# Four-layer graph network on one core: more of layer 0's and layer 2's second weights in two-part form, and five smaller re-orderings

## The chip, the cores and the metric

One core of one Trainium2 chip runs one launch. The metric is the device time of that launch in microseconds (us), the median of several runs.

## The reference, cut to what matters

128 nodes with 768 features pass four graph layers; each adds its result to x and normalises the sum. Layers 0 and 2 are pairs of attention convolutions over 2048 edges plus self-loops, layer 1 is a message network with typed nodes, layer 3 a relational convolution twice.

```python
def gat_conv(x, src, dst, W, a_src, a_dst, b, heads, out_ch):
    h = (x @ W).reshape(n, heads, out_ch)
    e = leaky_relu((h * a_src).sum(-1)[src] + (h * a_dst).sum(-1)[dst], 0.2)
    alpha = softmax of e over the edges with one dst
    return segment_sum(h[src] * alpha, dst).reshape(n, heads * out_ch) + b
# layer 0: 8 heads of 768, elu, then one head of 768 (W2 is 6144 x 768)
# layer 2: 4 heads of 512, elu, then one head of 768 (W2 is 2048 x 768)
# layer 3: three relations, xr = x @ W[r] (768 x 768), heads = 4, elu, then heads = 1
x = layernorm(x + layer(x))
```

## The kernel before, in words

Every engine has its own queue, written out by hand and kept in step by semaphores; nothing is reordered at run time. An instruction that waits holds up all that stands behind it in its queue.

**Weights.** All large weights come through one ring, `raw`, of eight slots (RAW, line 34). A chunk is three (in layer 2's W2 two) row blocks of 128 by 768 columns, 1152 KB. SP's queue issues them in one fixed order (line 384 on): for layer 0 `L0W1[i, a]` (a = 0, 1) and, two heads later, `L0W2[i - 2, a]`. Between the chunks it issues smaller loads: the rows a_src and a_dst of head g, copied to all partitions (`load_arow`, line 363), 384 KB each. Rows 1, 2 and 3 (SPREAD, line 285) come as one partition each and POOL copies them to all partitions (line 1941).

**Two ways to multiply.** `dense` (line 463) multiplies float32 weights straight from the ring: 12 instructions for one chunk against both halves of 384 columns (two per product). `split_half` (line 488) takes one half chunk in two parts: ACT copies it rounded to float32r (`hi`, line 1092), DVE subtracts that from the original (`lo`, line 1448), and TensorE makes three single products per row block, x_hi w_hi, x_hi w_lo, x_lo w_hi: 18 instructions for a chunk. SPLIT (line 103) lists the half chunks in this form, in order; four slots (PARTS, line 36) hold their parts, so `hi` of entry k waits for TensorE's last use of entry k - 4. `dense` counts `used` when it frees a ring slot; a split chunk frees it with its second half.

**Layer 0, one head g (lines 705 to 712).** TensorE runs W1[g, 0] and W1[g, 1] (split from head 2's first chunk on), between them `turn` (transposes the attention weights of g - 1, so it needs DVE's `weights`), then `aggregate_T(g - 1)`, then W2[g - 2, 0], `spread(g)` (needs DVE's first `dots`), W2[g - 2, 1]. W2 is `dense` for all heads. DVE's part of a head (line 1657 on): four `lo`, `dots(g)`, `elu_in(g - 1)` (adds the bias to the aggregate, then the minimum with 0), `scores(g)`, `elu_end(g - 1)`, `weights(g)`. ACT's part (line 1205 on): `turned_out`, four `hi`, `h_out`, two exponentials. After head 7, W2 of heads 6 and 7 follows (lines 713 to 723, `w2_last`) with the transposes of the edge features, then the last convolution (`final_out`, `dots(G0F)`).

**Layer 1.** Lines 812 to 818: L1M[0] (both halves), `turn_nodes(1)`, then L1M[1], whose left side is the ACT copy of those transposes, then L1M[2] and L1M[3].

**Layer 2, end (lines 924 to 936).** W2 of heads 0 to 3, all float32, the last one half by half (`w2_last`, line 608), then `gat_final`. In the meantime ACT and DVE make the two parts of L3W[1, 0, 0] and L3W[1, 0, 1] (lines 1337 and 1813), ahead of the last convolution's `dots` (line 1816).

**Layer 3, second convolution.** The parts of L3W[2, 0, 0]: four `hi` on ACT at line 1390, one `lo` on DVE at line 1852 between the two halves of the elu, the others from line 1858. At the end, ACT copies both halves of the last relation's product (lines 1419 to 1425; the second half waits for DVE's `qk_out`), and then the turned early weights (line 1427), which TensorE's `sum2` (line 1061) waits for.

Of the kernel before, what the change touches and what calls it, by code (L numbers as in the profile page):

```python
# [42 lines left out]
def build(nc, io, out):  # L43
    ctx = ExitStack()
    with ctx:
# [239 lines left out]
        SPREAD = (1, 2, 3)  # L285

        def loads_of(g):

            return sum(1 for u in range(g % 3, g + 1, 3) if u not in SPREAD)

        def vrow(g):

            q = 32 * (g - SPREAD[0])
            return [lay[q:q + 1, 1 + j, :] for j in range(2)]
# [164 lines left out]
        def _(pe):  # L459
# [28 lines left out]
            def split_half(o, n, h, start, stop, late=None):
# [10 lines left out]
                if late:  # L499
                    for j in range(m):  # L500
                        product(xhi, hi_of(k), j, j == 0, False)
                    for j in range(m):
# [1474 lines left out]
```

## Time and profile before

| what | us |
|---|---|
| median of 3 runs (lowest, highest) | 439.05 (438.90, 439.92) |
| the profiled execution, its own time | 441.67 |
| its span, first to last instruction | 439.4 |
| TensorE busy in the span | 414.5 |
| VectorE (DVE) busy | 262.1 |
| ScalarE (ACT) busy | 161.8 |

The span is what the rows below divide; the profiled execution's own time is 2.3 us above its span. A matmul row's time is the stretch of a run of instructions; where PE has no row, it stood still. "idle" in brackets behind a row is the time its engine had nothing running before it, with what ended that.

### The profile page before, as it was taken

What the parts mean: (1) busy time and instruction counts of PE and PEld (TensorE: products, weight loads), DVE (VectorE), ACT (ScalarE), POOL (GpSimd) and SP (SyncE); (2) the same over time, 40 slices, a digit from 0 to 9 for tenths busy, and PEclk for the clock granted to TensorE, in tenths of its full rate; (3) what the DMA queues carried; (4) which work ended last, traced back from release to release, by engine and by line L of the source; (5) the groups of instructions that cost most, each with busy time, mean ns of one, the idle gap of its engine ahead of it and who ended that gap; (6) DMA issues with size and microseconds to landing.
All of it is one profiled execution on the core that took longest, in us unless ns stands there. A gap on an engine that the chain in (4) does not pass through costs nothing.

```text
span 439.4 us, 5594 instructions
## 1 busy us (share of the span) xinstructions
PE 414.5 (94%) x2082; PEld 324.6 (74%) x2082; DVE 262.1 (60%) x559; ACT 161.8 (37%) x232; POOL 16.2 (4%) x25
## 2 busy tenths in 40 slices
PE   6997999999999999999999999998999989988983
PEld 3574778877866766886699989995465679987952
DVE  3977796678343579874254451152685656468755
ACT  2133534424112324641178861101134227374411
POOL 1090000000000000000000000000000000000000
PEclk9998999999999999999999969999999999999999
DMA  8999999999986508999990004494999939400001
GB/s 289 372 400 401 399 395 392 380 388 357 358 283 229 215 1 311 375 401 369 402 344 1 1 0 145 145 312 160 280 344 341 396 119 324 179 1 1 0 0 37
DMA packets 40766, 108.15 MB, mean 246 GB/s; under 512 B 4266, under 2 KB 4887, under 8 KB 40484
## 3 DMA queue, kind: packets, MB, share of 16 engines
q1 hardware_dynamic: 40308, 107.78, 67.1%
q8 instruction: 16, 0.26, 0.2%
q10 hardware_dynamic: 432, 0.02, 0.1%
q14 instruction: 10, 0.08, 0.1%
HBM read 107.40 MB, written 0.39 MB: 245 GB/s over the span
## 4 chain that ended last, share of the span: by engine, by line
PE 63%; issue 20%; DVE 8%; DMA 3%; ACT 2%; SPq 2%; POOL 0%; POOLq 0%; DVEq 0%; ACTq 0%
PE AC L483 14%; PE HP L497 6%; PE HP L483 5%; PE AC L770 5%; DMA raw<-L_gnn_W_dram 3%; PE AC L619 3%; PE TP L592 3%; PE SB L896 2%; PE AC L850 2%; PE HP L880 2%; PE TP L880 2%; PE SB L483 2%; PE TP L841 2%; PE AC L759 2%; PE AC L497 1%
## 5 line engine op out<-in xcount | busy, mean ns | idle before, releaser
L1452 DVE TENSOR_TENSOR parts<-raw,parts 128x1152 fp32r<-128x1152 f32 x46 | 61.4, 1377 | 21.7 <-ACT parts L1101 21.3
L483 PE MATMUL AC<-raw,elT 128*128 128x384 f32 x216 | 74.3, 495 | 0.0
L497 PE MATMUL HP<-parts 128*128 128x384 f32 x306 | 58.2, 343 | 1.7 <-DVE parts L1452 1.4
L483 PEld LDWEIGHTS AC<-raw,elT 128*128 128x128 f32 x216 | 40.4, 194 | 25.2 <-issue 2.2
L497 PEld LDWEIGHTS HP<-parts 128*128 128x128 f32 x306 | 52.8, 188 | 4.2 <-DVE parts L1452 2.0
L1101 ACT ACTIVATE parts<-raw 128x1152 fp32r<-128x1152 f32 x46 | 51.1, 1157 | 7.1 <-PE HP L497 5.1
L483 PE MATMUL HP<-raw,xT 128*128 128x384 f32 (+1 forms) x108 | 41.8, 534 | 0.3 <-ACT xT L1090 0.3
L483 PEld LDWEIGHTS HP<-raw,xT 128*128 128x128 f32 x108 | 19.7, 190 | 16.2 <-issue 9.1
L1483 DVE CUSTOM_DVE_ANT_0 tmp<-Hs,G 128x768 f32<-128x768 f32 (+1 forms) x24 | 22.1, 923 | 13.4 <-ACT Hs L1139 12.8
L1159 ACT ACTIVATE tmp<-tmp 128x768 f32<-128x768 f32 (+1 forms) x12 | 9.3, 772 | 47.3 <-DVE tmp L1517 47.3
L1757 DVE TENSOR_TENSOR parts<-tmp,parts 128x768 fp32r<-128x768 f32 x16 | 15.3, 958 | 18.0 <-ACT parts L1292 18.0
L770 PE MATMUL AC<-raw,lay 128*128 128x384 f32 x72 | 24.0, 486 | 0.0
L1511 DVE TENSOR_TENSOR tmp<-TP,biasT 128x384 f32<-128x384 f32 (+1 forms) x24 | 12.3, 512 | 12.8 <-PE TP L592 12.2
L770 PEld LDWEIGHTS AC<-raw,lay 128*128 128x128 f32 x72 | 13.5, 190 | 8.2
L1139 ACT ACTIVATE Hs<-HP 128x768 f32<-128x768 f32 (+1 forms) x12 | 8.9, 739 | 23.8 <-PE HP L483 10.5
L1723 DVE TENSOR_TENSOR parts<-raw,parts 128x1152 fp32r<-128x1152 f32 x12 | 15.9, 1353 | 2.0 <-ACT parts L1263 2.0
L524 PEld LDWEIGHTS SB<-ident,ones 128*128 128x128 f32 x134 | 16.1, 192 | 1.1
L592 PEld LDWEIGHTS TP<-att,Hs 128*128 128x128 f32 x128 | 15.8, 192 | 1.1 <-ACT att L1120 0.3
L524 PE MATMUL SB<-ident,ones 128*128 128x128 f32 x134 | 16.4, 275 | 0.0
L592 PE MATMUL TP<-att,Hs 128*128 128x128 f32 x128 | 16.2, 275 | 0.0
L850 PE MATMUL AC<-parts 128*128 128x384 f32 x64 | 13.9, 338 | 0.4 <-DVE parts L1757 0.4
L1922 POOL TENSOR_TENSOR mv<-mv,neghalf 128x1 f32<-128x1 f32 x5 | 2.8, 561 | 305.0 <-DVE mv L1535 305.0
(261 smaller groups left out, 647.5 us busy)
## 6 DMA issues: line engine op xcount, KB each, us to landing
raw<-L_gnn_W_dram SPq DMA_DIRECT2D x42, 1152.0 KB, 11.0
raw<-L_gnn_W_type_dram SPq DMA_DIRECT2D x12, 1152.0 KB, 6.6
raw<-L_gnn_W_dram SPq DMA_DIRECT2D x16, 768.0 KB, 6.1
raw<-L_gnn_msg_W_dram SPq DMA_DIRECT2D x6, 1152.0 KB, 16.3
raw<-L_gnn_agg_W_dram SPq DMA_DIRECT2D x4, 1152.0 KB, 11.2
G<-L_gnn_a_src_dram SPq DMA_DIRECT2D x7, 384.0 KB, 9.0
G<-L_gnn_a_dst_dram SPq DMA_DIRECT2D x7, 384.0 KB, 11.3
raw<-L_gnn_W_dram SPq DMA_DIRECT2D x6, 384.0 KB, 6.5
```

Of the source, the lines that this page charges most:

```text
L483: last = pe.matmul(o, left(kt), w[:, j, a:b], start=start and j == 0, stop=stop and j == k - 1)
L497: return pe.matmul(o, x[:, kt * P:(kt + 1) * P], w[:, j, :], start=start and first, stop=stop and final)
L524: pe.matmul(bank[:, 0:P], ones[:, :], ident[:, :], start=True, stop=True)
L592: last = pe.matmul(block_of(TP, k), hbuf(g)[:, k * P:(k + 1) * P], wtT, start=True, stop=True)
L770: last = pe.matmul(o, x[:, c:c + P], half(w[:, j, :], h), start=False, stop=stop and j == 2)
L850: last = pe.matmul(AC[:, h, 0:HALF], ohe[:, s, :], half(el[:, 2 * (s % 2) + m, :], h), start=s == 0 and m == 0, stop=s == ET - 1 and m == 1)
L880: last = pe.matmul(block_of(pair, c), w_of(n)[:, kt % 3, c * P:(c + 1) * P], right[:, kt * P:(kt + 1) * P], start=kt == 0, stop=kt == KT - 1)
L1101: act.activation(hi_of(k), half_of(k), ACT.Copy).then_inc(ev("hi_made"), 1)
L1452: dve.tensor_tensor(lo_of(k), half_of(k), hi_of(k).bitcast(F32), ALU.subtract).then_inc(ev("lo_made"), 1)
L1483: ins = dve.tensor_tensor_reduce(junk[:, 0:c], hbuf(g), arow(g)[j], 1.0, 0.0, ALU.mult, ALU.add, dot_of(g, j))
L1723: dve.tensor_tensor(type_slot(k, 1), half_3(w_of(L1T[t, a]), h), type_slot(k, 0).bitcast(F32), ALU.subtract)\
L1757: dve.tensor_tensor(el[:, 2 * (t % 2) + 1, :], tmp[:, t % 2, :], el[:, 2 * (t % 2), :].bitcast(F32), ALU.subtract)\
```

## The change

1. Layer 0: W2 of heads 2 to 5 gets its first chunk, W2 of heads 6 and 7 both chunks, in two-part form (eight chunks). The left side is split too: ACT rounds the elu's halves (`elu_hi`), DVE takes the rest (`elu_lo`).
2. Layer 0, heads 0 to 6: the bias of the aggregate is added on ACT, six blocks of 128 columns (`z_out`), in place of DVE's `elu_in`; DVE keeps the minimum (`zmin`).
3. Rows a_src and a_dst of heads 1 to 3 are loaded like the others, straight to all partitions; POOL's copies go.
4. Layer 1: `turn_nodes(1)` stands between the two halves of L1M[0].
5. Layer 2: W2 of heads 2 and 3 (four chunks of two blocks) in two-part form. Of L3W[1, 0, 0] one `lo` stands ahead of the last convolution's `dots`, the other behind `weights`; both of L3W[1, 0, 1] behind `x_lo(4)`.
6. Layer 3: both parts of L3W[2, 0, 0] are made earlier, before the elu; the copy of the last relation's second half stands behind that of the early weights.

SP and TensorE, with the order of the two-part chunks first:

```diff
-        SPLIT += [(L0W1[i, a], h) for i in range(FIRST + 1, H0) for a in range(2) for h in range(2)]
+        for i in range(FIRST + 1, H0):
+            SPLIT += [(L0W1[i, a], h) for a in range(2) for h in range(2)]
+            if i - LAG >= W2FIRST:
+                SPLIT += [(L0W2[i - LAG, 0], h) for h in range(2)]
+        SPLIT += [(L0W2[H0 - 2, a], h) for a in range(2) for h in range(2)]
+        SPLIT += [(L0W2[H0 - 1, a], h) for h in range(2) for a in range(2)]
         SPLIT += [(L1D["out_W", a], h) for h in range(2) for a in range(2)]
+        SPLIT += [(L2W2[2, a], h) for a in range(2) for h in range(2)]
+        SPLIT += [(L2W2[3, a], h) for h in range(2) for a in range(2)]
...
-                for g in range(4, G0F + 1):
+                for g in range(3, G0F + 1):
                     if n == L0W1[g - 3, 1] + RAW + 2:
...
-                if n in (2, 3, 4):
-                    load_arow(n - 1)
+                for g in (1, 2):
+                    if n == 3 * g + 2:
+                        load_arow(g)
...
+            def w2_half(g, a, h, n):
+
+                pe.wait_ge(ev("elu_lo"), elu_parts(g, a))
+                split_half(AC[:, h, 0:HALF], n, h, False, g == H0 - 1 and a == 1, ehi, elo)
...
             turn(H0 - 1)
-            w2(H0 - 2, 0, L0W2[H0 - 2, 0], False, False)
+            g = H0 - 2
+            w2_half(g, 0, 0, L0W2[g, 0])
             aggregate_T(H0 - 1)
-            w2(H0 - 2, 1, L0W2[H0 - 2, 1], False, False)
+            w2_half(g, 0, 1, L0W2[g, 0])
+            w2(g, 1, L0W2[g, 1], False, False)
...
-                dense(halves(HP), left_h, L1M[a], range(3 * a, 3 * a + 3), a == 0, a == 1)
-                if a == 0:
-                    turn_nodes(1)
+                dense(halves(HP), left_h, L1M[a], range(3 * a, 3 * a + 3), a == 0, a == 1,
+                      between=(lambda: turn_nodes(1)) if a == 0 else None)
...
+            for i, h, a in [(2, h, a) for a in range(2) for h in range(2)] + [(3, h, a) for h in range(2) for a in range(2)]:
+                pe.wait_ge(ev("elu2_lo"), i - 1)
+                split_half(AC[:, h, 0:HALF], L2W2[i, a], h, False, i == 3 and a == 1, *elu2_parts(i))
```

ACT, layer 0, then the end of layer 2 and of layer 3:

```diff
+            def z_out(g):
+
+                act.wait_ge(ev("summed"), g + 1)
+                act.wait_ge(ev("elu"), g)
+                for k in range(KT):
+                    c = g * KT + k
+                    ins = act.activation(tmp[:, 0, k * P:(k + 1) * P], block_of(TP, k), ACT.Identity, bias=biasT[:, c:c + 1])
+                ins.then_inc(ev("z"), 1)
...
+            for g in range(3, H0 - 1):
                 turned_out(g - 1)
...
+                if g - LAG >= W2FIRST:
+                    hi_chunk(L0W2[g - LAG, 0])
+                hi(L0W1[g + 1, 0], 0)
                 h_out(g, L0W1[g, 1])
...
+                hi(L0W1[g + 1, 0], 1)
+                z_out(g - 1)
+                hi(L0W1[g + 1, 1], 0)
                 elu_exp(g - 1)
                 expo(g)
...
+                hi(L0W1[g + 1, 1], 1)
+                if g - 1 >= W2FIRST:
+                    elu_hi(g - 1, 0)
...
             expo(g)
             elu_exp(g - 1)
-            turned_out(g)
-            elu_exp(g)
             for a in range(2):
                 for h in range(2):
-                    hi(L3W[1, 0, a], h)
+                    hi(L2W2[2, a], h)
+            turned_out(g)
+            elu2_hi(2)
+            elu_exp(g)
+            hi(L2W2[3, 0], 0)
+            hi(L2W2[3, 1], 0)
+            elu2_hi(3)
+            hi(L2W2[3, 0], 1)
+            hi(L2W2[3, 1], 1)
+            for h in range(2):
+                hi(L3W[1, 0, 0], h)
             final_out(G2F, L2W2[H2 - 1, 1])
...
+                act.wait_ge(ev("xr_half"), 1)
+                act.activation(half(G[:, r, :], 0), HP[:, 0, 0:HALF], ACT.Copy).then_inc(ev("xr_out"), 1)
             act.wait_ge(ev("turned2"), 1)
             act.activation(weight3_T(H3)[:, 0:2 * P], AC[:, 1, 0:2 * P], ACT.Copy).then_inc(ev("turned2_out"), 1)
+
+            act.wait_ge(ev("qk_out"), 5)
+            act.activation(half(G[:, REL - 1, :], 1), HP[:, 1, 0:HALF], ACT.Copy).then_inc(ev("xr_out"), 1)
```

DVE, layer 0 (heads 3 to 6, then the end), the end of layer 2, layer 3:

```diff
+            for g in range(3, H0 - 1):
+                if g - LAG >= W2FIRST:
+                    lo_chunk(L0W2[g - LAG, 0])
+                lo(L0W1[g + 1, 0], 0)
                 dots(g)
...
+                lo(L0W1[g + 1, 0], 1)
                 scores(g)
+                zmin(g - 1)
+                lo(L0W1[g + 1, 1], 0)
+                weights(g)
+                lo(L0W1[g + 1, 1], 1)
                 elu_end(g - 1)
...
+                if g - 1 >= W2FIRST:
+                    elu_lo(g - 1, 0)
...
+            lo_chunk(L0W2[g - 2, 0])
+            dots(g)
+            zmin(g - 1)
+            lo(L0W2[g - 1, 0], 0)
+            elu_end(g - 1)
+            scores(g)
+            elu_lo(g - 1, 0)
+            weights(g)
...
+            lo(L3W[1, 0, 0], 0)
             dots(G2F)
             scores(G2F)
             weights(G2F)
+            lo(L3W[1, 0, 0], 1)
...
-                if h == 0:
-                    lo(L3W[2, 0, 0], 0)
```

## Rows read from the trace of the kernel before

**Rows 1.** Stretches: us, then each engine's busy us, clock share, DMA share, GB/s.

```profile
37.20:64.70 27.50, 27.17 (x115) 19.56 (x116) 22.11 (x36) 12.29 (x15) 0.00 (x0) 0.94 1.03 398
64.70:80.40 15.70, 15.70 (x77) 12.49 (x76) 11.46 (x21) 6.55 (x8) 0.00 (x0) 1.00 0.98 376
...
34.65:37.20 2.55, 0.17 (x2) 0.01 (x1) 2.33 (x9) 1.57 (x3) 0.00 (x0) 1.00 1.03 401
...
38.56:41.97 3.41, 3.41 (x7) 1.72 (x6) 3.21 (x4) 1.38 (x2) 0.00 (x0) 0.50 1.03 402
```

**Rows 2.** The chain that ended last, layer 0: start, us, what.

```profile
51.99 0.33 PE SB L585
...
64.74 3.12 PE HP L497 x18
...
80.40 3.12 PE HP L497 x18
...
142.19 3.87 PE AC L619 x12
```

**Rows 3.** Timeline of DVE in head 4: start, us, line, operation.

```profile
72.09 0.96 DVE L1483 CUSTOM_DVE_ANT_0 tmp<-Hs,G 128x768 f32<-128x768 f32 x1
...
74.09 2.63 DVE L1452 TENSOR_TENSOR parts<-raw,parts 128x1152 fp32r<-128x1152 f32 x2
...
76.63 1.14 DVE L1511 TENSOR_TENSOR tmp<-TP,biasT 128x384 f32<-128x384 f32 x2
...
78.40 0.35 DVE L1489 TENSOR_SCALAR att<-SB,alph 128x128 f32<-128x128 f32 x1
...
79.45 0.96 DVE L1526 SCALAR_TENSOR_TENSOR elT<-tmp 128x768 f32<-128x768 f32 x1
...
80.44 0.29 DVE L1495 CUSTOM_DVE_ANT_0 att<-att,cnt 128x128 f32<-128x128 f32 x1
...
80.98 0.28 DVE L1500 TENSOR_SCALAR att<-att,red 128x128 f32<-128x128 f32 x1
```

**Rows 4.** Groups of ACT instructions by line: busy us, mean ns; idle before.

```profile
L1101 ACT ACTIVATE parts<-raw 128x1152 fp32r<-128x1152 f32 x46 | 51.1, 1157 | 7.1 <-PE HP L497 5.1 <-DMA raw<-L_gnn_W_dram 2.0
...
L1258 ACT ACTIVATE parts<-lay 128x384 fp32r<-128x384 f32 x8 | 4.1, 518 | 10.0 <-PE AC L761 6.8 <-DVE lay L1690 3.2
```

**Rows 5.** Timeline of ACT in layer 1: three biased copies of 128 columns.

```profile
273.86 0.88 ACT L1313 ACTIVATE lay<-HP,biasT 128x128 f32<-128x128 f32 x3 [3.77 <-PE HP L880]
```

**Rows 6.** DMA issues by tile: queue, count, KB each, median us to landing.

```profile
G<-L_gnn_a_src_dram SPq DMA_DIRECT2D x7, 384.0 KB, 9.0
```

**Rows 7.** Landing of the chunks issued at 17.42 (L0W1[3, 0]) and 51.69 (L0W1[5, 0]).

```profile
DMA to landing us min/median/max: 18.0/18.0/18.0
...
DMA to landing us min/median/max: 13.1/13.1/13.1
```

**Rows 8.** Timeline at the start: POOL's copies, and DVE's dots(1).

```profile
22.29 8.67 POOL L1941 PARTITION_BROADCAST G<-lay  x6 [19.87 <-DVE att L1500]
...
28.39 1.66 DVE L1483 CUSTOM_DVE_ANT_0 tmp<-Hs,G 128x768 f32<-128x768 f32 x1
```

**Rows 9.** Timeline of layer 1: L1M[1] behind the node transposes.

```profile
207.32 4.14 PE L483 MATMUL HP<-raw,lay 128*128 128x384 f32 x12 [0.58 <-ACT lay L1277]
```

**Rows 10.** The chain that ended last, end of layer 2: W2 of head 3.

```profile
343.16 5.16 PE AC L619 x16
```

**Rows 11.** Timeline behind it: ACT's copy for the dots, DVE's first score.

```profile
345.83 0.49 ACT L1154 ACTIVATE Hs<-AC 128x384 f32<-128x384 f32 x1 [4.09 <-PE AC L619]
...
349.99 0.35 DVE L1489 TENSOR_SCALAR att<-SB,alph 128x128 f32<-128x128 f32 x1 [0.16 <-PE SB L572]
```

**Rows 12.** Timeline of layer 3's second convolution.

```profile
397.79 1.36 DVE L1452 TENSOR_TENSOR parts<-raw,parts 128x1152 fp32r<-128x1152 f32 x1
...
404.59 4.95 PE L497 MATMUL HP<-parts 128*128 128x384 f32 x27 [0.63 <-DVE parts L1452]
...
426.33 1.56 PE L1064 MATMUL TP<-G,elT 128*128 128x384 f32 x4 [1.70 <-ACT elT L1427]
```

More of the change, by code:

```diff
@@ L37 @@
 FIRST = 2
+W2FIRST = 2
 LAG = 2
@@ L283, in arow @@
             return [G[:, 2 * (g % 3) + j, 0:width(g)] for j in range(2)]
-        SPREAD = (1, 2, 3)
         def loads_of(g):
[L289 to L294, printed above, removed]
+            return g // 3 + 1
         def hbuf(g):
@@ L485, in dense, with split_half @@
                         last.then_inc(ev(halves_out), 1)
+                    if between and i == 0:
+                        between()
                 last.then_inc(used, 1)
-            def split_half(o, n, h, start, stop, late=None):
+            def split_half(o, n, h, start, stop, left_hi=xhi, left_lo=xlo, late=None):
                 k = SPLIT.index((n, h))
@@ L1154, in final_out, with elu_hi @@
                     act.activation(half(hbuf(g), h), AC[:, h, 0:HALF], ACT.Copy).then_inc(ev("final_out"), 1)
+            def z_out(g):
[5 more added lines that the diff above has]
+                ins.then_inc(ev("z"), 1)
+            def elu_hi(g, a):
+                act.wait_ge(ev("elu"), g + 1)
+                if g > W2FIRST:
+                    if a == 1 and g == H0 - 1 or a == 0:
+                        act.wait_ge(used, L0W2[g - 1, a] + 1)
+                act.activation(half(ehi, a), half(elbuf(g), a), ACT.Copy).then_inc(ev("elu_hi"), 1)
             def elu_exp(g):
@@ L1383, in _ @@
                 act.activation(half(G[:, 2, :], h), HP[:, h, 0:HALF], ACT.Copy).then_inc(ev("xr_out"), 1)
+                if h == 0:
+                    for i in range(2):
+                        hi(L3W[2, 0, 0], i)
             for h in range(2):
@@ L1388, in _ @@
                 act.activation(half(G[:, 3, :], h), TP[:, h, 0:HALF], ACT.Copy).then_inc(ev("xrT_out"), 1)
-            for a in range(2):
-                for h in range(2):
-                    hi(L3W[2, 0, a], h)
+            for h in range(2):
+                hi(L3W[2, 0, 1], h)
             exp3(0)
@@ L1644, in _ @@
             dots(1)
-            elu_in(0)
+            zmin(0)
             scores(1)
@@ L1650, in _ @@
             lo_chunk(L0W1[3, 0])
-            elu_in(1)
+            zmin(1)
             scores(2)
@@ L1669, in _ @@
                     done(dve.tensor_scalar(eb2[:, :], eb2[:, :], -1.0, None, ALU.mult), "eb2_neg")
-            elu_in(H0 - 1)
-            elu_end(H0 - 1)
+            g = H0 - 1
+            lo_chunk(L0W2[g - 2, 0])
[6 more added lines that the diff above has]
+            weights(g)
+            lo(L0W2[g - 1, 0], 1)
+            elu_lo(g - 1, 1)
+            lo(L0W2[g - 1, 1], 0)
+            count["z"] = g
+            elu_in(g)
+            lo(L0W2[g - 1, 1], 1)
+            lo(L0W2[g, 0], 0)
+            elu_end(g)
+            for a in range(2):
+                elu_lo(g, a)
+            lo(L0W2[g, 1], 0)
+            for a in range(2):
+                lo(L0W2[g, a], 1)
             add_bias("L0_gnn_b2", 0)
@@ L1810, in _ @@
             elu_end(g - 1)
+            for h in range(2):
+                lo(L2W2[2, 0], h)
+            elu2_lo(2)
             elu_in(g)
+            for h in range(2):
+                lo(L2W2[2, 1], h)
             elu_end(g)
-            for a in range(2):
-                for h in range(2):
-                    lo(L3W[1, 0, a], h)
+            lo(L2W2[3, 0], 0)
+            elu2_lo(3)
+            lo(L2W2[3, 1], 0)
+            lo(L2W2[3, 0], 1)
+            lo(L2W2[3, 1], 1)
+            lo(L3W[1, 0, 0], 0)
             dots(G2F)
@@ L1824, in _ @@
             x_lo(4)
+            for h in range(2):
+                lo(L3W[1, 0, 1], h)
             add_bias("L3_gnn_b2", 4)
@@ L1833, in _ @@
             lo(L3W[1, 2, 1], 1)
+            for h in range(2):
+                lo(L3W[2, 0, 0], h)
             scores3(1)
```

130 lines of the change are left out of this document (72 added, 58 removed).

## The prediction, made before the changed kernel was run

> **What bounds the kernel now.** I read the page's busy shares, then the stretches, the chain of waits, the timeline of one head, and the landings of single chunks. In a head of layer 0 TensorE has no gap (15.70 of 15.70 us), DVE is busy for 11.46, and the DMA engines are full as well, at a share of 0.98 to 1.03 and 376 to 398 GB/s [rows 1]. The chain runs through TensorE: from one head's first chunk to the next one's it is 80.40 - 64.74 = 15.66 us; a float32 chunk takes 3.87, a two-part one 3.12 [rows 2]. So a chunk that changes form gives 0.75, or 0.70 with the changeover between the forms, as long as ACT and DVE have its parts ready and its bytes are there. DVE and DMA have little room, so I follow those two queues and not TensorE alone. Layer 0's W2 ends at 142.19 + 3.87 = 146.06. What is gained there is passed on whole: SP's next large loads wait for layer 1's edge weights, which follow that end.
>
> **Layer 0, start.** POOL's six copies run from 22.29 to 30.96; beside them DVE's first dot of head 1 takes 1.66 us, against 0.96 later [rows 8, 3]. The weights of head 1 come late by it: between 34.65 and 37.20 TensorE works 0.17 of 2.55 us, a stand of 2.4, and then from 38.56 runs 3.41 us at a granted clock of 0.50, the 1.2 GHz level, which loses half of that, 1.7 [rows 1]. The copies are now loads. SP issues six loads either way; a row is now two of 384 KB [rows 6], 0.79 MB, at 398 GB/s [rows 1] 1.98 us; all that stands behind it on SP's one queue lands later by 2.0 after the first row, 4.0 after the second, 5.9 after the third.
> Row 1 stands three chunks (1.18 MB, 2.96 each) ahead of W1[3, 0], which landed at 17.42 + 18.0 = 35.4 [rows 7]: it lands at 35.4 - 8.9 + 2.0 = 28.5, so dots(1) starts as now, but at 2.00 for its pair (72.09 to 74.09), then the minimum 0.6, scores 1.05, elu_end 0.99, weights 0.82 [rows 3]: done at 34.0, before TensorE gets there at 34.65. That stall goes, 2.4 + 1.7.
> Late next is row 2, behind W1[3, 0]: 35.4 + 4.0 = 39.4. DVE waits for it from 34 on. From there: dots 2.00, two `lo` at 1.27 (74.09 to 76.63), minimum 0.6, scores 1.05 [rows 3], an exponential 0.4 (an estimate, from elu_end's and the weights' starts), one `hi` 1.16 [rows 4], `lo` 1.36, elu_end 0.99, weights 0.82: 10.9, so turn(2) at 50.2. TensorE, no longer held at turn(1), stands ready at about 47.5 (from 34.8: two float32 chunks, an aggregate of 1.3, 0.6 for the spread and its wait, a two-part chunk of 3.12). A stand of 2.7 replaces that of 2.4, and head 3's turn comes 51.99 - 50.2 = 1.8 us sooner [rows 2]. If this stand too is followed by a slow stretch, 1.7 of it goes back; most returns in heads 4 to 6, where TensorE then waits less for what comes next.
>
> **Layer 0, heads 4 to 6.** TensorE's head is 15.66 - 0.70 = 14.96. DVE's head: six `lo` 7.6, dots 2.00, scores 1.05, minimum 0.6, weights 0.82, elu_end 0.99, in all 13.1 [rows 3]; the two additions of elu_in (1.14) have gone to ACT, as six biased copies of 0.88/3, 1.8 [rows 5], covered by DVE's `lo`. But the queues close a circle: elu_end, then on ACT elu_hi 0.52 and turned_out 0.3, the next `hi` 1.16 [rows 4], and only then DVE's next `lo`; with 0.3 behind the exponentials it is 15.35 a head. Bounds for that circle: DVE's 13.1 alone (all of ACT hidden), and 13.1 + 0.52 + 0.3 + 2 x 1.16 + 0.84 = 17.1 if a second `hi` and an elu exponential lie open too; I take 15.35, nearer to the rows' order. It eats some 1 us of lead, 0.4 a head.
> W1[5, 0] landed at 51.69 + 13.1 = 64.8 [rows 7]; now 70.7. Its `hi` stands ahead of h_out(4) (0.8, an estimate from `hi`'s 1.16 for half as much again), DVE's `lo` ends 0.6 after that, so the first dot ends at 70.7 + 1.16 + 0.8 + 0.6 + 1.0 = 74.2. TensorE's mark for head 4 is 64.74 - 1.8 = 62.9, and it wants that dot two W1 chunks, an aggregate and a two-part W2 chunk later, 10.8, at 73.7: a wait of 0.5. Later heads need 4 x 1.18 + 0.79 = 5.5 MB, 13.8 us, less than 14.96, so the lateness shrinks. With 0.35 twice for the circle, head 7's mark is 62.9 + 3 x 14.96 + 1.2 = 109.0 instead of 64.74 + 3 x 15.66 = 111.7: 2.7 gained.
>
> **Layer 0, the tail.** Five chunks give 3.5. Against it: the weights of head 7 now stand behind two `lo`, the minimum, elu_end and elu_lo, and come 1.3 after TensorE is ready; W2[5, 0] waits 0.3 for its first `lo`, W2[7] 0.9 for elu_lo(7) and 0.4 for its second chunk. Left: 0.6. Layer 0 in all: 1.8 + 0.9 + 0.6 = 3.3. For the four waits 0 (parts ready) and twice the sum (5.8) are the ends; the middle is what the queue order gives.
>
> **Layer 1.** L1M[1] stood 0.58 for ACT's copy of the transposes and ran 0.2 longer than 3.87 [rows 9]. Between L1M[0]'s halves the copy lies beside 1.9 us of matmuls: 0.75 gained (0.58 to 0.85).
>
> **Layer 2.** Sixteen float32 instructions of W2 take 5.16 [rows 10], a chunk 2.58; two-part it is 12 x 3.12/18 = 2.08, four chunks give 2.0. ACT's four `hi` stand ahead of turned_out(3) and cost TensorE 0.3, elu2_lo(3) another 0.2: W2 ends 1.5 sooner. The last convolution gains less: final_out, at 345.83 now [rows 11], still has to pass two `hi` of L3W[1, 0, 0] and comes no sooner, and one `lo` of 1.36 stands before dots. By that queue the first score moves from 349.99 [rows 11] to 349.15: 0.85 (0 to 1.5). The `lo` put behind `weights` and x_lo lie beside the aggregate and 3.1 us of products.
>
> **Layer 3.** The `lo` at 397.79 leaves the elu (0.4, as the second half must then wait for its sum), and the wait of 0.63 at 404.59 for the other `lo` goes [rows 12]: 1.05. At 426.33 TensorE stood 1.70 for the copy of the early weights, which had stood behind one that waits for DVE's dots; all that follows hangs on it: 1.65 (1.2 to 1.7).
>
> **Sum.** 3.3 + 0.75 + 0.85 + 1.05 + 1.65 = 7.6 us. The profiled execution took 441.67 (span 439.4, 2.3 around it): 434.1. It stood 2.6 over the median of 439.05, so the median becomes 431.5.
>
> **Rivals.**
> *TensorE keeps the pace.* Parts and bytes are always ready: layer 0 gives 1.8 + 3 x 0.7 + 3.5 = 7.4, in all 11.7: 427.4. Against it, DVE's 13.1 of 14.96 with a circle of 15.35 [rows 3, 4]. Chance 0.12.
> *Layer 0 gives nothing.* A circle of 16.4 costs 1.05 more in each of three heads, or a clock drop stays: 4.3 from the other layers remain, 434.8. That is also the time if the two-part form in layer 0 does nothing because its waits eat it. Chance 0.24.
> *The transfers become the pace, and it gets slower.* The DMA share of 1.03 [rows 1] speaks for it: the 5.9 us of added rows lengthen layer 0 whole, 439.05 - 4.3 + 5.9 = 440.7. It decides once chunks land more than some 11 us later: W1[5, 0] landed at 64.8 and was multiplied by 80.4, 15 us later, of which `hi` and `lo` need 4 [rows 2, 7]. 5.9 is half of that, which speaks against it. Chance 0.06. The Trainium skill, "Perfetto Trace Analysis", section "Identifying the Most-Contended Engine", says to improve the engine with the highest occupancy first; read so, layer 0's transfers come first, this change adds to them, and the result would be this rival's. The lead of the landed chunks over their use does not agree.
> *No difference.* Layer 0 loses 3 to 5 by longer circles and the clock: within 0.3% of 439.05. Chance 0.08.
>
> **How the numbers follow.** The forecast has 0.50. A measurement of this kernel can tell about 0.3% (1.3 us) from no change. Faster is the forecast and the first two rivals: 0.86; same 0.08; slower 0.06. The forecast's own range, from the bounds of the tail and of layer 2, is 429 to 434; to leave out no more than 2 in 10 it reaches to the first two rivals, 427.0 to 436.0.
>
> **What would show it.** Right: no stand at turn(1), one of 2 to 3 us before turn(2) near 50; heads 4 to 6 of 15.0 to 15.6; POOL without work between 6 and 100 us; W2 of layer 0 ending near 142.8; L1M[1] with no idle before it; the first score of layer 2's last convolution some 0.8 sooner against W2's start; no 0.63 and no 1.70 in layer 3. Wrong: heads over 16, or TensorE waiting for landings in every head.

## The result, and the profile after

The changed kernel took 431.79 us (median of 6 runs, 429.38 to 431.99) against 438.63 for the kernel before on the same chip (6 runs): a ratio of 0.9844, with a 95% interval of 0.9816 to 0.9873. A second series, timed beside the orders further below, gave 429.65 against 437.41, 0.9813 (0.9777 to 0.9849). The forecast was 431.5, in a range of 427.0 to 436.0. The runs differ by their mean granted clock: at 0.996 the changed kernel took 429.4 and the kernel before 436.1 to 437.6, at lower clocks they took up to 432.0 and 441.5, so that a median can be off by 2 us.

The profiled execution of the changed kernel took 429.38 us, its span 427.6, 11.8 less than the span before. Not all of that is the change. Before, the granted clock was 0.50 (the 1.2 GHz level) in two stretches, 38.56 to 41.97 [rows 1] and 257 to 264; here in neither. The first lies in layer 0 and cost 1.7 there [rows 1]. The second lies in a part of layer 1 that the change leaves as it was: the products there take 8.12 instead of 10.45, 2.3 of the 11.8. So I compare parts from mark to mark. On the page TensorE is busy for 403.2 us (before 414.5), DVE for 285.1 (262.1), ACT for 200.1 (161.8).

First TensorE in layer 0 (timeline: start, us, engine, line, operation, in brackets the idle time before it and what ended it).

```profile
34.80 0.27 PE L597 MATMUL SB<-ident,att 128*128 128x128 f32 x1
...
50.21 0.33 PE L597 MATMUL SB<-ident,att 128*128 128x128 f32 x1 [2.37 <-DVE att L1583]
...
62.51 3.58 PE L509 MATMUL HP<-parts 128*128 128x384 f32 x18
...
74.04 0.49 PE L587 MATMUL SB<-ident,alph 128*128 128x128 f32 x2 [0.26 <-DVE alph L1566]
...
124.54 0.33 PE L597 MATMUL SB<-ident,att 128*128 128x128 f32 x1 [0.82 <-DVE att L1583]
...
131.12 1.80 PE L509 MATMUL AC<-parts 128*128 128x384 f32 x9 [0.20 <-DVE parts L1538]
...
134.38 3.63 PE L509 MATMUL AC<-parts 128*128 128x384 f32 x18 [0.59 <-DVE parts L1606]
...
138.65 3.37 PE L509 MATMUL AC<-parts 128*128 128x384 f32 x18
```

The stand at turn(1) [rows 1] is gone; turn(2) comes at 50.21 behind one of 2.37. Then the heads, from first chunk to first chunk (stretches: length, busy time of PE, PEld, DVE, ACT, POOL, granted clock, DMA share, GB/s), which answer to the head of [rows 1].

```profile
62.51:77.94 15.43, 15.18 (x83) 13.23 (x82) 12.23 (x22) 9.32 (x16) 0.00 (x0) 1.00 1.03 401
77.94:93.29 15.35, 15.18 (x83) 13.24 (x82) 13.40 (x22) 10.51 (x18) 0.00 (x0) 1.00 1.03 391
93.29:108.35 15.06, 15.06 (x84) 13.24 (x82) 13.31 (x22) 10.51 (x18) 0.00 (x0) 1.00 1.03 394
```

They take 15.43, 15.35 and 15.06, instead of 15.66 each; DVE is busy for up to 13.4 of it, before for 11.46. The chain of waits shows what became the bound in this trace. From head 3's turn on it ran through TensorE alone [rows 2]; now it leaves it (start, us, what):

```profile
24.76 14.45 DMA G<-L_gnn_a_dst_dram
39.33 0.96 DVE tmp L1566
...
62.96 3.12 PE HP L509 x18
...
67.20 18.67 DMA raw<-L_gnn_W_dram
85.90 1.18 ACT parts L1127
...
88.37 0.95 DVE tmp L1566
...
103.43 0.95 DVE tmp L1566
...
138.89 3.12 PE AC L509 x18
```

Row 2's transfer ends at 39.2 and releases head 2's dots; the landing of W1[6, 0] at 85.87 releases the dots of head 5; from there the chain goes through DVE and ACT alone for a head, from dots to dots in 103.43 - 88.37 = 15.06. The last W2 ends at 138.89 + 3.12 = 142.01, before at 146.06 [rows 2]: layer 0 gained 4.05 by these two traces, the 1.7 of the slow stretch among it.

The later layers, TensorE's timeline, with the marks that answer to [rows 9, 10, 12]:

```profile
198.26 2.10 PE L493 MATMUL HP<-raw,lay 128*128 128x384 f32 x6
200.20 0.49 PE L805 MATMUL TP<-ident,tmp 128*128 128x128 f32 x3
200.53 5.97 PE L493 MATMUL HP<-raw,lay 128*128 128x384 f32 x18
...
329.61 4.62 PE L509 MATMUL AC<-parts 128*128 128x384 f32 x24
...
334.40 4.46 PE L509 MATMUL AC<-parts 128*128 128x384 f32 x24 [0.16 <-DVE parts L1925]
...
392.80 6.53 PE L509 MATMUL HP<-parts 128*128 128x384 f32 x36
...
405.40 4.03 PE L493 MATMUL HP<-raw,xT 128*128 128x384 f32 x12
...
414.44 1.56 PE L1090 MATMUL TP<-G,elT 128*128 128x384 f32 x4
```

No wait ahead of L1M[1], none among the 36 products at 392.80, none ahead of 414.44. Against marks: L1M[0] to L1M[2] 8.07, before 8.91 (0.84 gained); start of layer 2's W1 to the last convolution's spread 47.58, before 48.47 (0.89); in layer 3, 0.35 from its first products up to the transposes of the elu, 0.91 from there to the dense chunk (13.73, before 14.64), 1.67 from it to the early weights (9.04, before 10.71). With layer 0 that makes 8.7; with the 2.3 of the clock 11.0 of 11.8. Without the 1.7 of the first slow stretch the change itself is left with 7.0.

### The profile page after: what moved, and what is told of

The parts are those of the page before. It is cut to its first block, busy times and chain, and to the rows that moved or that the text cites. A ratio compares the mean times of both kernels' runs of the same rounds, so it can differ in the third digit from the quotient of the medians.

```text
span 427.6 us, 5865 instructions
## 1 busy us (share of the span) xinstructions
PE 403.2 (94%) x2146; PEld 329.7 (77%) x2146; DVE 285.1 (67%) x579; ACT 200.1 (47%) x308; POOL 7.6 (2%) x19
## 4 chain that ended last, share of the span: by engine, by line
PE 46%; issue 23%; DVE 13%; DMA 10%; ACT 5%; SPq 2%; POOL 0%; POOLq 0%; DVEq 0%; ACTq 0%
PE HP L493 6%; PE AC L796 5%; DMA raw<-L_gnn_W_dram 4%; PE AC L509 4%; DMA G<-L_gnn_a_dst_dram 3%; PE AC L493 3%; DVE parts L1538 3%; PE AC L875 2%; DMA Hs<-L_gnn_agg_b_dram 2%; ACT parts L1127 2%; PE SB L921 2%; PE HP L905 2%; PE TP L905 2%; PE SB L493 2%; PE HP L509 2%
## 5 line engine op out<-in xcount | busy, mean ns | idle before, releaser
L1538 DVE TENSOR_TENSOR parts<-raw,parts 128x1152 fp32r<-128x1152 f32 (+1 forms) x70 | 89.3, 1309 | 18.1 <-ACT parts L1127 17.4
L1127 ACT ACTIVATE parts<-raw 128x1152 fp32r<-128x1152 f32 (+1 forms) x70 | 76.7, 1124 | 17.0 <-DMA raw<-L_gnn_W_dram 10.3
L509 PE MATMUL AC<-parts 128*128 128x384 f32 x228 | 43.1, 341 | 0.9 <-DVE parts L1606 0.6
L493 PE MATMUL AC<-raw,elT 128*128 128x384 f32 x128 | 43.3, 486 | 0.0
L509 PEld LDWEIGHTS AC<-parts 128*128 128x128 f32 x228 | 39.1, 188 | 2.4 <-DVE parts L1606 0.9
L493 PEld LDWEIGHTS AC<-raw,elT 128*128 128x128 f32 x128 | 23.4, 190 | 14.2 <-issue 0.5
L1566 DVE CUSTOM_DVE_ANT_0 tmp<-Hs,G 128x768 f32<-128x768 f32 (+1 forms) x24 | 20.8, 868 | 13.1 <-ACT Hs L1165 6.8
L1838 DVE TENSOR_TENSOR parts<-raw,parts 128x1152 fp32r<-128x1152 f32 x12 | 15.9, 1354 | 2.0 <-ACT parts L1335 2.0
L875 PE MATMUL AC<-parts 128*128 128x384 f32 x64 | 13.9, 338 | 0.4 <-DVE parts L1872 0.4
## 6 DMA issues: line engine op xcount, KB each, us to landing
raw<-L_gnn_W_type_dram SPq DMA_DIRECT2D x12, 1152.0 KB, 11.8
```

What stands on the lines that cost most here:

```text
L493: last = pe.matmul(o, left(kt), w[:, j, a:b], start=start and j == 0, stop=stop and j == k - 1)
L509: return pe.matmul(o, x[:, kt * P:(kt + 1) * P], w[:, j, :], start=start and first, stop=stop and final)
L875: last = pe.matmul(AC[:, h, 0:HALF], ohe[:, s, :], half(el[:, 2 * (s % 2) + m, :], h), start=s == 0 and m == 0, stop=s == ET - 1 and m == 1)
L1127: act.activation(hi_of(k), half_of(k), ACT.Copy).then_inc(ev("hi_made"), 1)
L1538: dve.tensor_tensor(lo_of(k), half_of(k), hi_of(k).bitcast(F32), ALU.subtract).then_inc(ev("lo_made"), 1)
L1566: ins = dve.tensor_tensor_reduce(junk[:, 0:c], hbuf(g), arow(g)[j], 1.0, 0.0, ALU.mult, ALU.add, dot_of(g, j))
```

## The experiments

Twelve runs, each timed beside runs of the kernel before. Ratios are against those; their intervals are some 0.7% wide, 3 us, so that small terms are read from the traces. The first transposition of attention weights (head 0's turn) comes at 24.9 to 25.8 from trace to trace, so layer 0 as a whole is counted from there to the end of its last W2: 141.85 - 25.46 = 116.4 in the changed kernel's trace.

**Layer 0 alone**: layers 1 to 3 as before.

```diff
-        SPLIT += [(L2W2[2, a], h) for a in range(2) for h in range(2)]
-        SPLIT += [(L2W2[3, a], h) for h in range(2) for a in range(2)]
...
```

> Layer 0 as in the changed kernel (parts 1 to 3), layers 1 to 3 as in the kernel before. Theory (every part counts for itself, and layer 0's gain is passed on whole): the changed kernel's trace ends layer 0's W2 4.1 us sooner than the trace of before, so 438.6 - 4.1 = 434.5, between 433.5 and 435.5; by the forecast's own term of 3.3 it would be 435.3. Rival, layer 0 gives nothing and its end is made up for later: 438.6, within 1. Rival, the whole gain is layer 0's: 431.8.

Measured: 433.45 against 437.34, ratio 0.9902 (0.9864 to 0.9940), by that 4.3 less. That layer 0 gives nothing is excluded; 3.3 and 4.1 both lie in the interval. The rival that the whole gain is layer 0's would be the changed kernel's ratio, 0.9844, and lies outside it. In its trace layer 0 takes 140.64 - 25.11 = 115.5, and heads 4 to 6 take 14.92 each, without a wait for a landing, though the code of layer 0 is the changed kernel's.

**Layer 3 alone**: the kernel before with part 6.

```diff
-                if h == 0:
-                    lo(L3W[2, 0, 0], 0)
...
-            lo(L3W[2, 0, 0], 1)
...
+            act.wait_ge(ev("qk_out"), 5)
+            act.activation(half(G[:, REL - 1, :], 1), HP[:, 1, 0:HALF], ACT.Copy).then_inc(ev("xr_out"), 1)
```

> The kernel before with layer 3's two re-orderings alone (part 6). Theory: 0.4 at the elu, 0.63 for the wait on the late part, 1.65 for the copy of the early weights: 2.7 in all, 438.6 - 2.7 = 435.9, between 435.4 and 436.5; in the trace no wait over 0.3 us before the dense L3W[2, 2] and none of 1.70 before sum2. Rival, only the copy at the end counts, as the elu then waits for its sum: 437.0. Rival, nothing: 438.6.

Measured: 435.59 against 437.34, ratio 0.9941 (0.9909 to 0.9972), by that 2.6 less. The rival's 1.6 lies in the interval too; the trace excludes it. TensorE's timeline, first in layer 0, which is the one of the kernel before:

```profile
37.21 0.33 PE L585 MATMUL SB<-ident,att 128*128 128x128 f32 x1 [2.71 <-DVE att L1500]
37.38 4.04 PE L483 MATMUL AC<-raw,elT 128*128 128x384 f32 x12
...
62.61 3.58 PE L497 MATMUL HP<-parts 128*128 128x384 f32 x18
...
396.28 1.18 PE L539 MATMUL TP<-ident,tmp 128*128 128x128 f32 x6 [0.24 <-DVE tmp L1855]
397.41 6.51 PE L497 MATMUL HP<-parts 128*128 128x384 f32 x36
...
410.00 4.03 PE L483 MATMUL HP<-raw,xT 128*128 128x384 f32 x12
...
419.04 1.56 PE L1064 MATMUL TP<-G,elT 128*128 128x384 f32 x4
```

13.72 to the dense chunk and 9.04 behind it, as in the changed kernel: both terms are layer 3's own. The wait of 0.63 [rows 12] was worth 0.92. Its row counts only the time in which nothing ran, and the nine products ahead of it had started to drain: from their start at 402.10 to 404.59 it is 2.49, and nine of 36 products take 6.35 / 4 = 1.59, so 0.90 was lost.

The rows of layer 0 tell something about the start. The stand at turn(1) is there, 2.71, but the clock behind it is 1.00: the first W2 chunk takes 4.04, in the profile before 5.74, and head 4 starts at 62.61, not at 64.28 as there. The changed kernel's head 4 starts at 62.51. At like clock the start has gained 0.1. Layer 0 as a whole takes 144.23 - 24.96 = 119.3 here.

**Rows by POOL again**: part 3 undone.

```diff
+            for g in SPREAD:
+                pool.wait_ge(ev(f"vrow{g}"), 32)
...
+                    pool.partition_broadcast(arow(g)[j], vrow(g)[j]).then_inc(ev("vectors"), 1)
```

> The changed kernel, rows 1 to 3 copied by POOL again (part 3 undone). Theory: head 1's dots take 1.66 us again beside POOL, a stand of 2 to 2.4 comes back at turn(1), and head 3's turn comes some 1.8 later; W1[5, 0] lands 5.9 sooner, near 64.8, which gives back only the 0.4 that heads 4 and 5 now wait for their dots, because DVE and ACT set 15.35 a head: 431.8 + 1.8 - 0.4 = 433.2, between 432.5 and 434.5. Rival, the landings are what sets heads 4 to 6: with the bytes 5.9 us sooner they run at TensorE's 15.0 and the copies cost nothing in all: 431.5 or less.

Measured: 428.74, ratio 0.9789 (0.9750 to 0.9828). The expected 433.2 is out: undoing the row loads costs nothing, and may gain. What it gains is not clear of the noise. Its heads (stretches), its turn(1) and its last W2 (timeline):

```profile
62.55:77.46 14.91, 14.91 (x83) 13.29 (x82) 12.71 (x19) 9.88 (x18) 0.00 (x0) 1.00 1.03 392
77.46:92.38 14.92, 14.92 (x83) 13.29 (x82) 13.18 (x22) 10.27 (x18) 0.00 (x0) 1.00 1.02 397
92.38:107.30 14.92, 14.92 (x83) 13.29 (x82) 13.19 (x22) 10.27 (x18) 0.00 (x0) 1.00 1.03 401
```

```profile
29.40 1.66 DVE L1579 CUSTOM_DVE_ANT_0 tmp<-Hs,G 128x768 f32<-128x768 f32 x1
...
36.63 0.33 PE L607 MATMUL SB<-ident,att 128*128 128x128 f32 x1 [1.15 <-DVE att L1596]
...
137.51 3.37 PE L519 MATMUL AC<-parts 128*128 128x384 f32 x18
```

Beside POOL a dot takes 1.66 again, but the stand at turn(1) is 1.15, not 2.4: the additions of the bias, 1.14 on DVE, have left that way with part 2. Behind it the clock stays at 1.00. Head 4 starts at 62.55, as in the changed kernel at 62.51; its heads run at TensorE's own 14.92, with chunks that land 6 to 7 us sooner, and layer 0 takes 140.72 - 25.61 = 115.1.

**W2 of heads 2 to 5 in float32 again.**

```diff
-W2FIRST = 2
+W2FIRST = 6
```

> The changed kernel with the first chunk of W2 of heads 2 to 5 multiplied in float32 again (heads 6 and 7 stay in parts). Theory: DVE and ACT set 15.35 a head in the changed kernel, so four chunks give only some 0.3 each against TensorE's 15.66, and a head takes 15.66 here: 431.8 + 1.2 = 433.0, between 432.5 and 433.7. Rival, TensorE sets the pace and each chunk is worth its 0.70: 434.6. Rival, the parts cost as much as they save: 431.8.

Measured: 431.69, ratio 0.9860 (0.9823 to 0.9898), 2.0 above the changed kernel's second series. The profiled execution has a clock of 0.50 behind the stand at turn(2): W1[3, 1] takes 4.96 there instead of 3.37. Without those 1.6 layer 0 takes 144.54 - 25.61 - 1.6 = 117.3, that is 0.9 to 1.8 more than in the four traces with the changed layer 0 (115.5 to 116.4; two of them belong to kernels below). The theory's 1.2 lies in that, 2.8 do not. Its reason does not fit so well: heads 4 to 6 take 15.66 here and 14.92 in three of those four traces, so a chunk there gives its 0.74 and not 0.3. Some of it is lost again behind head 6: turn(7) comes without a stand here, and behind one of 0.72 to 0.82 there.

**The changed kernel again, and three other orders of its loads and of DVE.**

> The changed kernel once more, as the level for the runs beside it. On this chip the kernel before was 437.3 in the last group; with the ratio of 0.9844 that is 430.5, between 429.5 and 432.

Measured: 429.65, ratio 0.9813 (0.9777 to 0.9849). In its trace the spread of head 2 waits 0.88, so head 4 starts at 63.40 instead of 62.51, and heads 4 to 6 take 14.92 each without a wait. Head 4's first dot starts at 72.91 in this trace and at 73.02 in the other. So the end of the dots is fixed, by the landing, and TensorE waits for it or does not, according to when it comes: 8.0 behind head 4's first chunk there (the high part starts at 70.55), 7.0 here (70.44), and 7.1 in the kernel with layer 0 alone. Layer 0 takes 141.58 - 25.53 = 116.1. DVE's first dots of heads 4, 5 and 6 start at 72.91, 87.97 and 103.03, 15.06 apart, while TensorE's heads take 14.92: it uses up a lead.

```diff
-                    if n == L0W1[g - 3, 1] + RAW + 2:
+                    if n == (L0W1[g + 1, 0] + 1 if 4 <= g <= 6 else L0W1[g - 3, 1] + RAW + 2):
...
-                if n == L0W1[5, 0]:
+                if n == L0W1[7, 1]:
```

> The changed kernel with rows 4 to 6 loaded behind W1[5, 0], W1[6, 0], W1[7, 0] instead of one to two chunks earlier, and the bias row of the last convolution behind layer 0's W1: W1[5, 0] should land 4.9 sooner (two rows of 1.97 and a bias of 0.98), near 65.6 instead of 70.5. The old theory (DVE and ACT close a circle of 15.35 a head) expects heads 4 to 6 unchanged, 15.43, 15.35, 15.06, and the time within 0.3 of the changed kernel. The new one, after rows by POOL ran heads of 14.92: the late landing of a head's first W1 chunk, through its part, h_out and the first dots, is all that heads 4 to 6 lose, so each takes 14.9 to 15.0 and the kernel is 1.1 faster (0.8 to 1.4).

Measured: 432.13, ratio 0.9853 (0.9813 to 0.9892): no gain in the time. W1[5, 0] landed at 64.78, as wanted, and heads take 14.92 to 14.94, but that proves little: they do so with the loads as they were, too, and head 4 starts late here, at 63.89, behind a slow stretch (timeline):

```profile
50.09 0.47 PE L597 MATMUL SB<-ident,att 128*128 128x128 f32 x1 [2.38 <-DVE att L1583]
50.22 4.82 PE L509 MATMUL HP<-parts 128*128 128x384 f32 x18
```

The same stand of 2.4 as in the changed kernel, and behind it a clock of 0.50, with 4.82 instead of 3.37. Without those 1.4 layer 0 takes 115.4, at the lower end of the changed kernel's 115.5 to 116.4. A miss in the time, and open in what it was to show.

```diff
-                for g in (1, 2):
-                    if n == 3 * g + 2:
-                        load_arow(g)
+                if n == 5:
+                    load_arow(1)
+                    load_arow(2)
```

> The changed kernel with row 2 loaded right behind row 1, ahead of both chunks of W2[0] and of W1[3, 0] (which then lands 2.0 later, near 39.2). Theory: the stand of 2.37 ahead of turn(2) hangs on row 2; dots(2) start at 35.9 instead of 39.3, but then the parts of W1[3, 0], the minimum, scores, and a part of W1[3, 1] still stand ahead of the weights, so turn(2) comes at 49.4, 0.8 sooner, and heads 4 and 5 wait for their landings that much longer: the total 0 to 0.5 faster. Rival, the stand goes whole and is kept: 2.4 faster.

Measured: 429.28, 0.4 under the changed kernel beside it, which is within the noise. turn(2) comes at 48.84, still behind a stand of 2.23: row 2 held it, and behind row 2 stands DVE's queue. Head 4, from 61.15 on, then waits 0.26 ahead of its spread again and takes 15.43, the next two 15.07 and 15.05.

```diff
             scores(2)
+            weights(2)
             lo(L0W1[3, 1], 0)
             elu_end(1)
-            weights(2)
```

> The last two edits together, and the weights of head 2 ahead of the first low part of W1[3, 1] on DVE: by the queues the weights are done near 46.1, before TensorE gets there at 47.5, so no stand at turn(2); with the bytes of heads 4 to 6 in time each takes 14.9 to 15.0. Head 7's mark comes at 104.9 instead of 108.35 and the kernel is 3.4 faster than the changed one (2.4 to 4.0). Rival, the ring and the transfers give the lead back, heads 4 to 6 wait: 1 faster or less.

Measured: 426.94 (426.56 to 427.93), 2.7 under the changed kernel beside it, ratio to before 0.9754 (0.9718 to 0.9790). No stand at turn(2) (0.40 inside the chunk behind it), no fall of the clock there, head 7 at 105.23 (expected 104.9). Heads (stretches) and DVE's dots (timeline):

```profile
60.11:75.11 15.00, 15.00 (x83) 13.23 (x82) 13.26 (x22) 10.35 (x18) 0.00 (x0) 1.00 1.03 401
75.11:90.17 15.06, 15.06 (x83) 13.24 (x82) 13.32 (x22) 10.40 (x18) 0.00 (x0) 1.00 1.02 369
```

```profile
85.25 0.95 DVE L1566 CUSTOM_DVE_ANT_0 tmp<-Hs,G 128x768 f32<-128x768 f32 x1
...
92.46 1.36 DVE L1538 TENSOR_TENSOR parts<-raw,parts 128x1152 fp32r<-128x1152 f32 x1 [0.21 <-ACT parts L1127]
...
95.34 0.56 DVE L1606 TENSOR_TENSOR parts<-elT,parts 128x384 fp32r<-128x384 f32 x1 [0.66 <-ACT parts L1199]
96.50 3.90 DVE L1538 TENSOR_TENSOR parts<-raw,parts 128x1152 fp32r<-128x1152 f32 x3 [0.59 <-ACT parts L1127]
100.31 0.95 DVE L1566 CUSTOM_DVE_ANT_0 tmp<-Hs,G 128x768 f32<-128x768 f32 x1
```

Here no landing holds anything, and a head takes 15.06 all the same: the dots follow each other in 100.31 - 85.25 = 15.06, 13.32 of work and three waits for ACT, 1.46. That is the circle of the forecast, 0.3 shorter than its 15.35.

**The bias on DVE again**: part 2 undone.

```diff
-            zmin(1)
+            elu_in(1)
...
-                z_out(g - 1)
```

> The changed kernel with the bias of heads 0 to 6 added on DVE again (part 2 undone): 1.14 a head goes from ACT's 1.65 to DVE. The forecast's theory (a circle through DVE and ACT of 15.35, with DVE's 13.1 on it) expects heads 4 to 6 of 15.9 to 16.4 and 2 to 3 slower. The theory after the first two groups (landings alone hold the heads back, DVE has 1.8 to spare) expects heads of 14.9 to 15.4 as in the changed kernel; at the start, where no low part covers it, the additions of heads 0 and 1 stand on the way to turn(1) and turn(2): a stand of 0.5 to 1.1 at turn(1), and the total 0 to 1 slower.

Measured: 436.76 against 437.35 before, ratio 0.9982 (0.9951 to 1.0014), 7 more than the changed kernel. Stretches from head 4 on, and the timeline where W2[4, 0] waits and at head 7's turn:

```profile
66.52:81.47 14.95, 14.95 (x83) 13.33 (x82) 13.21 (x22) 8.42 (x11) 0.00 (x0) 1.00 1.03 401
81.47:97.27 15.80, 15.42 (x84) 13.35 (x82) 13.99 (x24) 8.85 (x11) 0.00 (x0) 1.00 1.02 391
97.27:113.51 16.24, 15.40 (x83) 13.32 (x82) 14.44 (x24) 8.86 (x11) 0.00 (x0) 1.00 1.03 400
```

```profile
51.71 5.96 PE L509 MATMUL HP<-parts 128*128 128x384 f32 x18
...
106.29 3.36 PE L509 MATMUL AC<-parts 128*128 128x384 f32 x18 [0.83 <-DVE parts L1534]
...
132.05 0.33 PE L597 MATMUL SB<-ident,att 128*128 128x128 f32 x1 [1.97 <-DVE att L1579]
```

The older theory, of a circle, is right, and the one that I had put in its place, that landings alone hold the heads back, falls. 1.15 more on DVE makes the head 16.24 once the lead is used up, that is 15.06 and the whole of the additions; DVE had nothing to spare. At the start there is no stand at turn(1), where 0.5 to 1.1 was expected: with the rows loaded directly it is gone even with the bias on DVE. I had read its 1.8 of idle time in a head as room; it is the waits of the circle. To that come a stand of 3.56 at turn(2), with a clock of 0.50 behind it (5.96 for a chunk of 3.37), and one of 1.97 at turn(7).

**Layer 2's last convolution freed from layer 3's parts.**

```diff
-            for h in range(2):
-                hi(L3W[1, 0, 0], h)
-            final_out(G2F, L2W2[H2 - 1, 1])
+            final_out(G2F, L2W2[H2 - 1, 1], lambda: [hi(L3W[1, 0, 0], h) for h in range(2)])
...
```

> The changed kernel with layer 2's last convolution freed from the parts of L3W[1, 0, 0]: ACT makes both high parts between the two halves of final_out, DVE makes the low parts behind weights and behind the normalised x. The forecast said that final_out still has to pass two high parts and that one low part of 1.36 stands ahead of the dots, so that only 0.85 of W2's 1.5 arrives. If so, final_out of the first half comes some 1.2 sooner, its dots lie beside W2's second half, and the first score comes 0.8 sooner against the start of layer 2's W1: 0.8 faster (0.5 to 1.0), 428.9 at the last group's 429.65. Rival, the dots of the second half hang on the end of W2 alone: 0 to 0.2 faster. Rival, layer 3 now waits for the low parts: slower by up to 1.3.

Measured: 430.21, ratio 0.9834 (0.9805 to 0.9863); against 0.9813 for the changed kernel the time tells nothing. Timeline of the changed kernel, then of this one:

```profile
335.83 2.22 ACT L1127 ACTIVATE parts<-raw 128x1152 fp32r<-128x1152 f32 x2 [0.65 <-PE AC L509]
337.96 0.47 ACT L1182 ACTIVATE Hs<-AC 128x384 f32<-128x384 f32 x1
...
341.22 0.35 DVE L1572 TENSOR_SCALAR att<-SB,alph 128x128 f32<-128x128 f32 x1
```

```profile
338.40 0.49 ACT L1182 ACTIVATE Hs<-AC 128x384 f32<-128x384 f32 x1 [1.69 <-PE AC L509]
...
342.06 0.35 DVE L1570 TENSOR_SCALAR att<-SB,alph 128x128 f32<-128x128 f32 x1 [0.17 <-PE SB L584]
```

In the changed kernel final_out stands right behind the two high parts, as forecast; here it waits for TensorE alone. Against the start of layer 2's W1 (292.81 and 294.34) the first score comes at 48.41 there and 47.72 here, 0.69 sooner, and at layer 3's transposes 0.66 of it are left (98.86 and 98.20). So the parts of L3W[1, 0, 0] held back what W2 had gained, and layer 3 did not wait for the later ones. Whether ACT's high parts or DVE's low part did it is not separated, as the edit moved both: in the changed kernel final_out ends at 338.43 and DVE's low parts at 338.39.

**All orders together** (the last edit on top of the three before the bias), then with head 7's bias on ACT too:

```diff
-            count["z"] = g
-            elu_in(g)
             lo(L0W2[g - 1, 1], 1)
+            count["z"] = g + 1
+            zmin(g)
...
             hi_chunk(L0W2[g - 1, 1])
+            z_out(g)
             hi(L0W2[g, 0], 0)
```

> All orders of layer 0 (row 2 early, weights of head 2 first, rows 4 to 6 and the bias later) together with the order of layer 2's last convolution. Both stand for themselves if the stages are in series: 426.9 - 0.8 = 426.1 (425.5 to 427).

Measured: 426.61, ratio 0.9750 (0.9716 to 0.9783), within the range. The time can't tell whether layer 2's order adds anything to the 426.94.

> The same with the last head's bias added on ACT too, behind the high parts of W2[6, 1], and the low part of W2[6, 1] ahead of the minimum on DVE. Theory: layer 0's end waits on DVE's queue (0.20 ahead of W2[6], 0.59 ahead of W2[7]), and 1.15 of additions leave it: W2[7] waits 0.1 or nothing, layer 0's W2 ends 0.5 sooner, 425.6. Rival, the circle of aggregate, bias, exponential and elu sets it: ACT's copies take 1.66 against 1.15, and it comes out 0.3 later.

Measured: 425.70 (425.33 to 428.55), ratio 0.9741 (0.9707 to 0.9774): faster than both kernels, the fastest of the study, though the intervals of the last three orders overlap. Its last term is not what I expected: from head 7's first chunk to the end of W2 it takes 33.25, without it 33.47. The wait of 0.20 ahead of W2[6]'s last quarter is gone, that ahead of W2[7] grew from 0.56 to 0.80, so 0.2 came of 0.5, between theory and rival. Its trace also shows a price of the later rows: head 6 takes 15.47, as its dots wait 0.33 for the landing of their own row.

## Why the prediction was right

The sum, 7.6 us, was near what the change gives, 7.0 by the marks of the two traces without the slow stretch; the medians moved by 6.8 and 7.8. Layers 1 to 3 came out term by term. In layer 0 the 3.3 is right as a sum and by luck: counted from head 0's turn, the changed layer 0 takes 116.4, 116.1, 115.5 and 116.0 in four traces (changed kernel, the same again, layer 0 alone, layer 2's convolution freed), against 119.3 before at like clock, 2.9 to 3.7 less; but the first of its three terms was too large by about as much as the other two were too small. Step by step:

- **Start, 1.8.** The signs came as forecast: no stand at turn(1), one of 2.37 at turn(2) (forecast 2.7), which row 2's landing and DVE's queue behind it set, head 4's mark at 62.96 of the chain (forecast 62.9). The term was mis-sized all the same. Its 1.8 rests on the 1.7 of a slow stretch that the one profiled execution before had and that the kernel before does not always have: in the trace with part 6 alone it is missing, behind a stand of 2.71, and what the changed kernel's start gains on that one is 0.1 (62.61 - 62.51), or between -0.2 and 0.6 in the four traces when it is counted from head 0's turn. A stand of 2.4 went and one of 2.37 came. The cause of the first stand was right: with the rows loaded directly it is gone whole, with the bias on DVE or not. With POOL's copies it is 2.4 to 2.7, or 1.15 when the bias has left DVE, which the forecast had costed in heads 4 to 6 only. That part 3 gains nothing in all was not seen.
- **Heads 4 to 6, 0.9.** Measured 46.98 - 45.84 = 1.14 over three heads (111.72 - 64.74 before, 108.35 - 62.51 now). The wait of 0.5 in head 4 for W1[5, 0] is there: the high part starts at 70.55 (forecast landing 70.7), dots end at 74.0, the head is 0.5 longer than 14.92. Head 5's 0.43 was no circle but a second landing, of W1[6, 0] at 85.87, 15.35 behind that of W1[5, 0]. In the other three traces neither shows, heads take 14.92 (the sign was 15.0 to 15.6), and the gain is 2.2. The two terms of 0.35 for the circle were mis-sized: the circle is 15.06, not 15.35, a loss of 0.14 over 14.92, which a lead of half a microsecond hides for three heads. I had added 2.3 of waits for ACT; three of 0.66, 0.59 and 0.21 are there, as the high part behind the turned weights lies in part beside DVE's elu_lo.
- **Tail, 0.6.** Measured 34.34 - 33.21 = 1.13 (146.06 - 111.72, and 142.01 - 62.96 - 45.84). The waits were 0.82 at turn(7) (forecast 1.3), 0.20 in W2[6], and 0.59 ahead of W2[7] (0.9); the 0.3 ahead of W2[5, 0] and the 0.4 ahead of W2[7]'s second chunk did not come. These 1.6 of idle time do not close the sum, 3.5 - 1.13 = 2.4: from start to start the three places cost 1.0, 0.4 and 1.0. The middle between the two ends was too dark by half a microsecond.
- **Layer 1, 0.75**: 0.84. **Layer 2, 0.85**: 0.89, with W2 1.47 shorter (forecast 1.5), and the reason, the parts of L3W[1, 0, 0] ahead of final_out and dots, shown by moving them away.
- **Layer 3, 1.05 and 1.65**: 1.26 and 1.67. What was off is the wait of 0.63: read from the row's idle time, it cost 0.92 from start to start.

Of the rivals, *TensorE keeps the pace* is right for heads 4 to 6 in three of four traces, where 14.92 a head was reached on a lead of the bytes and of DVE. Its 7.4 for layer 0 is far from the 2.9 to 3.7, by the start's 1.8 and by the tail, 1.13 in place of 3.5. *Layer 0 gives nothing* is excluded by the kernel with layer 0 alone. *The transfers become the pace* was right in its mechanism for two heads of one trace, by 0.9 us, and far from its price: layer 0 is shorter by 2.9 to 3.7 with a DMA share of 1.03 in every head. The rule that I set beside it, from the Trainium skill, "Perfetto Trace Analysis", section "Identifying the Most-Contended Engine", ranks engines by occupancy and DMA by its use of the HBM's rate; here the order in which rows and chunks stand in the queue was worth 2.7 us together with the place of head 2's weights in DVE's queue, at the same number of bytes.

What stays open: whether loading rows 4 to 6 later has a gain of its own (in that run the clock and the spread from trace to trace hide it), what moves head 4's lead over its landing by 1.0 us from trace to trace, and whether POOL's copies of rows 1 to 3 together with the better orders would beat 425.7; neither was separated.

## What to carry to other kernels

When one engine's share falls, work out the period of the queues behind it as a closed circle, with each wait between two engines in it, and compare periods: here TensorE's 14.92 and the circle's 15.06 lay so close that a lead of half a microsecond decided which of them a trace shows. An engine's idle time inside such a circle is no room: adding 1.15 us to DVE, idle for 1.7 of a head, cost 1.15 in full. Price a wait from start to start of the work around it, not by the idle time in its row. And before a slow clock stretch is counted as a gain, see in a second trace whether it belongs to the kernel: here 1.7 of 7.6 did not.

## What the runs showed of the hardware that was not expected

- The same stand of TensorE ahead of turn(2), 2.23 to 2.38 us, was followed by a granted clock of 0.50 (the 1.2 GHz level) in two profiled executions (W1[3, 1] in 4.82 and 4.96) and by full clock in five (3.37 to 3.39). With the rows by POOL, the stand of 2.38 ahead of turn(1) was followed by 0.50 (a W2 chunk in 5.74), one of 2.71 by full clock (4.04). A stand of 3.56 ahead of turn(2) was followed by 0.50 too (5.96). In the three kernels with all orders, which have no such stand, the clock stayed at 1.00 there. One profiled execution can thus be off by 1.5 us or more, which is more than most terms of this sum. What decides between the two is not shown.
- DVE beside POOL's copies took 1.66 for a dot of 0.96, and 4.04 for two low parts that take 2.63 otherwise.
